# The low part of h made on GpSimd one projection later, h one batch sooner, and VectorE's order around it, in a graph layer of 64 batches

## The chip, the cores and the metric

One core of one Trainium2 chip. The metric is the device time of one execution in microseconds (us), the median of 3 runs. Engine names in the profile: PE is TensorE's matmul, PEld its weight load, DVE is VectorE, ACT is ScalarE, POOL is GpSimd, SP is SyncE, which issues the DMAs.

## The reference, cut to what matters

The input x has 64 batches of 128 rows and 1024 nodes (float32). h is the row-wise layer norm of x with negative values set to zero. From the mean of h over all batches an adjacency of 1024 x 1024 is made (cosine similarity plus Gumbel noise, symmetrised, weighted by common neighbours, normalised by the degrees); call it Wn. Then for each batch:

```python
xw  = jnp.einsum('nbt,to->nbo', xp, weight)          # projection: 128 x 128 weight
out = jnp.einsum('sd,sbt->dbt', Wn, xw) + bias       # 1024 x 1024 product
x   = x + jnp.transpose(out, (1, 2, 0))
```

The per-batch part is some 75% of the time, and the change lies in it.

## The kernel before, in words

The first 165 us or so compute statistics, the mean, the adjacency and its weights. After that 64 batches go through in 32 pairs p = 0 to 31; pair p works on batches 2p and 2p+1 and prepares batches 2p+2 and 2p+3.

A batch b is prepared thus. ScalarE makes h (L651) from x and copies it as f16 into `h_hi` (L655; both in `high_fixed(b)`). GpSimd makes the remainder `h_lo = h - h_hi` (L585, `low_h(b)`). TensorE projects with three groups of products per node block (L1514 to L1516, `project(b)`, 24 matmuls of 128 columns) into PSUM and raises `y_done`. VectorE scales that from PSUM into `z` (L1075, `scale_y(b)`). There is one buffer for h, and two each for h_hi and h_lo, taken in turn.

The product with Wn is a Strassen-Winograd scheme. VectorE makes sums S1 to S4 of blocks of z (L1090 to L1102, `add_left`), ScalarE rounds each left operand to f16 (L696, `high_left`), VectorE makes the remainder (L1113, `low_left`), and TensorE runs the products P1, P7, P6, P5, P3, P4 (L1541), 12 matmuls of 512 columns each: high by high, high by low, low by high. From pair 2 on two pairs form a couple, an even one and an odd one, which share product P2 through seven quarter products Q1 to Q7 (L1574; 6 matmuls of 256 columns each). There are 15 couples, pairs 2 and 3 up to 30 and 31.

TensorE's order within a couple: even pair P1, Q1, P7, P6, projection of 2p+2, Q2, P5, projection of 2p+3, P3, P4; odd pair P1, Q6, Q7, P7, P6, projection, Q5, P5, projection, Q4, Q3, P3, P4. The products share few PSUM banks, so other engines empty them between: ScalarE copies bank A after P1 (`keep_u1`, L718), after P6 (`keep_u2`, L724) and after P5 (`keep_u4`, L730). VectorE adds Q1 to it (`add_q1`, L1167), and Q2 waits for that sum; it seeds bank E (`seed_e`, L1190), adds Q6, Q7 and Q5 (L1174, L1176, L1182, L1184), sums and scales C22 (`sum_c22`, L1214 from PSUM and L1216 in SBUF), scales C12 and C21 (`scale_c`, L1198) and C11 (`scale_c11`, L1204), and adds bias and x (`add_x`, L1228, 1024 wide, all in SBUF), after which SyncE stores the batch and loads another one into the place of its x. The next pair's P1 waits until `scale_c` with P3 has emptied bank A (`c12_ready`), its P7 until `sum_c22` has emptied bank D.

Every engine runs its own list, written out by hand, strictly in order; they meet only by semaphores. On GpSimd the list from batch 4 on is `low_h(b)` alone, which waits for h_hi of its batch. On ScalarE each pair p begins with `high_fixed(2p+2)`, then `keep_u1`, `high_fixed(2p+3)`, `keep_u2`, the rounding of the next pair's P1 and P2 (or A22's quarter, `high_a22`), `keep_u4`, in even pairs `high_sums` (L702), and last `high_next`: the rounding for P7, P5, P6, P3, P4. VectorE's lists are `even_pair` and `odd_pair`.

Of the kernel before, what the change touches and what calls it, by code (L numbers as in the profile page):

```python
# [59 lines left out]
def gnn_program(nc, x, weight, bias, gumbel, out):  # L60
# [22 lines left out]
    with ExitStack() as ctx:  # L83
# [167 lines left out]
        def first_slot(p):  # L251

            return p % 2
# [259 lines left out]
        def _(pool):  # L513
# [68 lines left out]
            def low_h(b, parity):  # L582

                pool.wait_ge(h_hi_ready, b - 1)
                pool.tensor_tensor(h_lo[:, parity], h[:], h_hi[:, parity], ALU.subtract).then_inc(h_lo_ready, 1)  # L585
# [7 lines left out]
                                   pattern=[[-1, P]], channel_multiplier=1).then_inc(nmask_ready, 1)  # L593

            for b in range(4, B):
                low_h(b, b % 2)

        @block.scalar
        def _(act):
# [57 lines left out]
            def high_fixed(b):  # L657
                high_h(b, b // XB + 1, b // G, b % G, b % XB)
# [39 lines left out]
            def high_sums(p):  # L698

                act.wait_ge(quarter_sums_ready, 4 * couple(p) + 4)  # L700
                act.wait_ge(q_done, all_q(p))
                act.copy(left_q[:, 0, 0:4], z_q[:]).then_inc(sums_hi_ready, 1)  # L702
# [108 lines left out]
            def high_next(p, kinds):  # L811
                for k in kinds:
                    high_left(p + 1, k)

            high_next(0, HI_ORDER[2:])
            for p in range(1, PAIRS - 1):
                high_fixed(2 * p + 2)
                keep_u1(p)
                high_fixed(2 * p + 3)
                keep_u2(p)  # L820
                high_left(p + 1, P1)
                if even_of_couple(p):
                    high_a22(p + 1)
                else:
                    high_left(p + 1, P2)
                keep_u4(p)
                if even_of_couple(p):
                    high_sums(p + 1)
                high_next(p, HI_ORDER[2:])
            keep_u1(PAIRS - 1)  # L830
            keep_u2(PAIRS - 1)
# [3 lines left out]
        def _(dve):  # L835
# [233 lines left out]
            def scale_y(b):  # L1069
                dve.wait_ge(y_done, b + 1)  # L1070
                if b % 2:
                    of = z[:, A21:A22 + 1]
                else:
                    of = z[:, A11:a12_place(b // 2) + 1:a12_place(b // 2)]
                dve.tensor_tensor(of.rearrange("p e (c n) -> p e c n", n=P),  # L1075
                                  y_bank(b).rearrange("p (e c n) -> p e c n", c=KS, n=P),
                                  dinv_rows.rearrange("p (e c) n -> p e c n", c=KS), ALU.mult).then_inc(y_ready, 1)
# [26 lines left out]
            def low_left(p, k):  # L1104

                parity = p % 2
                dve.wait_ge(left_hi_ready, left_count(p, k, HI_ORDER))
                if p == 0:
                    dve.scalar_tensor_tensor(out=left[:, parity, k, 1], in0=z[:, LEFT[k]], scalar=live_inv[:, 0:1],
                                             in1=left[:, parity, k, 0], op0=ALU.mult,  # L1110
                                             op1=ALU.subtract).then_inc(left_lo_ready, 1)
                else:
                    dve.tensor_tensor(left[:, parity, k, 1], z[:, place_in_z(p, LEFT[k])], left[:, parity, k, 0],  # L1113
                                      ALU.subtract).then_inc(left_lo_ready, 1)

            def add_quarters(p):

                first, second = (z[:, a12_place(p - 1), w] for w in ACROSS)
                other, last = (z[:, a12_place(p), w] for w in ACROSS)
                n = 4 * couple(p)  # L1120
                dve.wait_ge(y_ready, (p - 2) * 2 + 1)
                dve.wait_ge(sums_hi_ready, couple(p))
                dve.tensor_tensor(z_q[:, QS1], other, last, ALU.add).then_inc(quarter_sums_ready, 1)
                dve.tensor_tensor(z_q[:, QS3], first, other, ALU.subtract).then_inc(quarter_sums_ready, 1)
                dve.wait_ge(quarter_sums_ready, n + 1)
                dve.tensor_tensor(z_q[:, QS2], z_q[:, QS1], first, ALU.subtract).then_inc(quarter_sums_ready, 1)
                dve.wait_ge(quarter_sums_ready, n + 3)
                dve.tensor_tensor(z_q[:, QS4], second, z_q[:, QS2], ALU.subtract).then_inc(quarter_sums_ready, 1)
# [7 lines left out]
            def low_a22(p):  # L1136

                dve.wait_ge(a22_hi_ready, couple(p) + 1)
                dve.wait_ge(y_ready, (p - 2) * 2 + 1)
                dve.tensor_tensor(left_q[:, 1, QA22], z[:, a12_place(p), W4:H], left_q[:, 0, QA22],  # L1140
                                  ALU.subtract).then_inc(a22_lo_ready, 1)
# [53 lines left out]
            def scale_c(p, k, which, slot, m, ready):  # L1195

                dve.wait_ge(product_done, done_count(p, k))
                dve.tensor_tensor(half(slot, m), bank(which), dinv_row[:, m * H:m * H + H], ALU.mult).then_inc(ready, 1)  # L1198

            def scale_c11(p):  # L1200

                dve.wait_ge(q_done, q_count(p, Q4 if odd_of_couple(p) else Q3))
                first_free(p)
                dve.tensor_tensor(half(first_slot(p), 0), c11_bank(p), dinv_row[:, 0:H], ALU.mult).then_inc(c11_ready, 1)  # L1204
# [5 lines left out]
            def sum_c22(p):  # L1210
                dve.wait_ge(u4_ready, p + 1)
                if p:
                    dve.wait_ge(result_stored[2], p * 16)
                dve.tensor_tensor(half(2, 1), u4[:], bank(BANK_D), ALU.add).then_inc(c22_summed, 1)  # L1214
                dve.wait_ge(c22_summed, p + 1)
                dve.tensor_tensor(half(2, 1), half(2, 1), dinv_row[:, H:N], ALU.mult).then_inc(c22_ready, 1)  # L1216

            def add_x(e, p, cols_=slice(0, N)):

                slot = 2 if e else first_slot(p)  # L1220
                if e:
                    dve.wait_ge(c22_ready, p + 1)
                    if cols_.start == 0:
                        dve.wait_ge(c21_ready, p + 1)
                else:
                    dve.wait_ge(c11_ready, p + 1)
                    dve.wait_ge(c12_ready, p + 1)
                dve.scalar_tensor_tensor(out=result[:, slot, cols_], in0=result[:, slot, cols_], scalar=bias_sb[:, 0:1],  # L1228
                                         in1=x2[(2 * p + e) % XB][:, cols_], op0=ALU.add,
                                         op1=ALU.add).then_inc(result_ready[e], 1)  # L1230
# [73 lines left out]
            def even_pair(p):  # L1304

                add_q1(p)
                seed_e(p)
                scale_y(2 * p + 2)
                low_left(p + 1, P1)
                add_quarters(p + 1)  # L1310
                sum_c22(p)
                scale_y(2 * p + 3)
                low_a22(p + 1)
                low_sums(p + 1)
                add_left(p + 1, S3)
                first_free(p)
                scale_c(p, P3, BANK_A, first_slot(p), 1, c12_ready)
                add_left(p + 1, S1)
                add_left(p + 1, S2)
                add_left(p + 1, S4)  # L1320
                low_left(p + 1, P7)
                low_left(p + 1, P6)
                scale_c(p, P4, BANK_E, 2, 0, c21_ready)
                low_left(p + 1, P5)
                low_left(p + 1, P3)
                low_left(p + 1, P4)
                add_x(1, p)

            def odd_pair(p):

                add_q6_q7(p)
                seed_e(p)
                scale_y(2 * p + 2)
                add_q5(p)
                low_left(p + 1, P1)
                low_left(p + 1, P2)
                sum_c22(p)
                scale_y(2 * p + 3)
                add_left(p + 1, S3)
                add_left(p + 1, S1)  # L1340
                add_left(p + 1, S2)
                add_left(p + 1, S4)
                first_free(p)
                scale_c(p, P3, BANK_A, first_slot(p), 1, c12_ready)
                scale_c11(p - 1)
                scale_c11(p)
                low_left(p + 1, P7)
                add_x(0, p - 1)
                add_x(0, p)
                low_left(p + 1, P6)  # L1350
                scale_c(p, P4, BANK_E, 2, 0, c21_ready)
                low_left(p + 1, P5)
                low_left(p + 1, P3)
                low_left(p + 1, P4)
                add_x(1, p)

            def last_pair(p):

# [359 lines left out]
```

## Time and profile before

| | us |
|---|---|
| median of 3 runs (856.73 to 857.57) | 857.47 |
| the profiled execution | 855.36 |
| its span, first to last instruction | 853.6 |
| PE busy | 801.2 (94%) |
| DVE busy | 791.7 (93%) |
| ACT busy | 466.3 (55%) |
| POOL busy | 214.7 (25%) |

The span is about 1.8 us shorter than that execution's time, and the execution 2.1 us shorter than the median. Busy time on DVE includes time in which an instruction has been issued and is held up. In the timeline a row merges neighbouring instructions of one kind; the brackets at its end give the idle time of the engine before it and what ended it.

### The profile page before, as it was taken

To read this page: it belongs to the slowest core of one execution; us is meant where nothing else is said; L and a number is where in the kernel's file an instruction comes from. 1 tells how busy PE (TensorE), PEld (TensorE's weight loads), DVE (VectorE), ACT (ScalarE), POOL (GpSimd) and SP (SyncE) were. 2 spreads that over 40 slices of the span, in tenths; PEclk is the share of its full clock that TensorE was granted. 3 is DMA by queue.
4 is the path that set the end of the run, shared out by engine and by line. 5 is a ranking of instruction groups with operands and counts; after the bars stand their busy time and mean duration, and the time that the engine had idled before them with its cause. 6 is when DMAs were issued, how large, how long until landed. Compare 5 with 4: busy or idle time off the path is not lost.

```text
span 853.6 us, 13435 instructions
## 1 busy us (share of the span) xinstructions
PE 801.2 (94%) x5027; PEld 445.6 (52%) x5027; DVE 791.7 (93%) x1158; ACT 466.3 (55%) x625; POOL 214.7 (25%) x233
## 2 busy tenths in 40 slices
PE   2999989999899999999999999999999999999997
PEld 1444564535555555555555555555555555555554
DVE  6999787998999999999999999999999999999996
ACT  3999658984454545454545454545454545454531
POOL 3777560002121212121212121212121212121210
PEclk9999999999999999999999999999999999999999
DMA  9999920023123131314131414141414141414012
GB/s 344 420 420 423 424 89 2 2 98 106 68 72 127 71 127 69 130 67 132 64 134 63 137 59 139 58 141 55 143 54 145 51 148 50 149 50 149 25 75 98
DMA packets 29103, 110.50 MB, mean 129 GB/s; under 512 B 2920, under 2 KB 3056, under 8 KB 28016
## 3 DMA queue, kind: packets, MB, share of 16 engines
q1 hardware_dynamic: 28896, 109.66, 34.7%
q8 instruction: 40, 0.66, 0.3%
q14 instruction: 23, 0.19, 0.1%
q10 hardware_dynamic: 144, 0.00, 0.0%
HBM read 76.09 MB, written 33.56 MB: 128 GB/s over the span
## 4 chain that ended last, share of the span: by engine, by line
PE 46%; DVE 42%; issue 5%; ACT 4%; POOL 2%; DMA 1%; SPq 0%; DVEq 0%; ACTq 0%; POOLq 0%
PE ps L1541 35%; DVE result L1228 10%; DVE left L1113 8%; PE ps L1574 5%; DVE halves L882 4%; DVE halves L874 4%; DVE result L1198 2%; DVE z L1075 2%; POOL noise L573 2%; PE ps L1514 2%; PE ps L1516 2%; PE ps L1515 2%; DVE result L1214 1%; DVE z L1099 1%; DVE result L1216 1%
## 5 line engine op out<-in xcount | busy, mean ns | idle before, releaser
L1541 PE MATMUL ps<-right,left 128*128 128x512 f16 x2328 | 518.5, 379 | 2.6 <-ACT u L730 0.7
L1541 PEld LDWEIGHTS ps<-right,left 128*128 128x128 f16 x2328 | 226.5, 98 | 258.4 <-DVE result L1198 3.6
L585 POOL TENSOR_TENSOR h_lo<-h,h_hi 128x1024 f16<-128x1024 f32 x62 | 136.9, 2207 | 557.0 <-ACT h_hi L655 557.0
L696 ACT CAST left<-z 128x512 f16<-128x512 f32 x202 | 120.1, 617 | 209.1 <-DVE z L1090 99.3
L1113 DVE TENSOR_TENSOR left<-z,left 128x512 f16<-128x512 f32 x202 | 158.9, 823 | 11.2 <-ACT left L696 10.9
L1228 DVE SCALAR_TENSOR_TENSOR result<-result,bias_sb,x 128x1024 f32<-128x1024 f32 (+1 forms) x65 | 135.3, 2099 | 0.2
L651 ACT ACTIVATE h<-x,norms 128x1024 f32<-128x1024 f32 x62 | 76.9, 1240 | 44.2 <-POOL h_lo L585 43.9
L1514 PE MATMUL ps<-w_hi,h_hi 128*128 128x128 f16 x496 | 86.3, 219 | 0.0
L1515 PE MATMUL ps<-w_lo,h_hi 128*128 128x128 f16 x496 | 86.3, 219 | 0.0
L1516 PE MATMUL ps<-w_hi,h_lo 128*128 128x128 f16 x496 | 86.3, 219 | 0.0
L1397 PE MATMUL ps<-x_most,ident 128*128 128x512 f32 x166 | 74.6, 611 | 11.9 <-ACT x_most L613 11.9
L1075 DVE TENSOR_TENSOR z<-ps,dinv_y 128x1024 f32<-128x1024 f32 x60 | 72.9, 1215 | 0.0
L655 ACT CAST h_hi<-h 128x1024 f16<-128x1024 f32 x62 | 64.8, 1046 | 2.0
L613 ACT ACTIVATE x_most<-x_most,norms 128x1024 f32<-128x1024 f32 x56 | 64.9, 1227 | 1.6 <-POOL norms L557 1.6
L1397 PEld LDWEIGHTS ps<-x_most,ident 128*128 128x128 f32 x166 | 32.2, 196 | 53.6 <-issue 37.7
L1574 PE MATMUL ps<-right,left_q 128*128 128x256 f16 x450 | 56.5, 273 | 0.0
L1514 PEld LDWEIGHTS ps<-w_hi,h_hi 128*128 128x128 f16 x496 | 48.5, 98 | 7.4 <-issue 0.2
L1515 PEld LDWEIGHTS ps<-w_lo,h_hi 128*128 128x128 f16 x496 | 48.5, 98 | 7.2
L1516 PEld LDWEIGHTS ps<-w_hi,h_lo 128*128 128x128 f16 x496 | 48.5, 98 | 0.0
L1574 PE MATMUL ps<-right,left 128*128 128x256 f16 x180 | 24.7, 273 | 24.5 <-DVE ps L1167 24.5
L1574 PEld LDWEIGHTS ps<-right,left_q 128*128 128x128 f16 x450 | 42.8, 98 | 8.1
L1198 DVE TENSOR_TENSOR result<-ps,dinv_row 128x512 f32<-128x512 f32 x66 | 44.9, 681 | 0.0
(177 smaller groups left out, 810.8 us busy)
## 6 DMA issues: line engine op xcount, KB each, us to landing
x<-in_x_dram SPq DMA_DIRECT2D x64, 512.0 KB, 4.2
out_dram<-result SPq DMA_DIRECT2D x63, 512.0 KB, 2.8
x_most<-in_x_dram SPq DMA_DIRECT2D x27, 1024.0 KB, 17.9
x_most<-in_L_gnn_gumbel_dram SPq DMA_DIRECT2D x8, 1024.0 KB, 20.9
x_end<-in_x_dram SPq DMA_DIRECT2D x4, 1024.0 KB, 19.4
x_most<-in_x_dram SPq DMA_DIRECT2D x2, 256.0 KB, 3.3
x_most<-in_x_dram SPq DMA_DIRECT2D x1, 512.0 KB, 6.1
dinv_row<-dinv_dram SPq DMA_DIRECT2D x1, 512.0 KB, 4.2
```

Source lines behind the costliest of these rows:

```text
L585: pool.tensor_tensor(h_lo[:, parity], h[:], h_hi[:, parity], ALU.subtract).then_inc(h_lo_ready, 1)
L651: act.activation(h[:], x2[slot][:], ACT.Relu, scale=scale, bias=shift).then_inc(h_ready, 1)
L696: act.copy(left[:, parity, k, 0], z[:, place_in_z(p, of)]).then_inc(left_hi_ready, 1)
L1075: dve.tensor_tensor(of.rearrange("p e (c n) -> p e c n", n=P), y_bank(b).rearrange("p (e c n) -> p e c n", c=KS, n=P), dinv_rows.rearrange ...
L1113: dve.tensor_tensor(left[:, parity, k, 1], z[:, place_in_z(p, LEFT[k])], left[:, parity, k, 0], ALU.subtract).then_inc(left_lo_ready, 1)
L1228: dve.scalar_tensor_tensor(out=result[:, slot, cols_], in0=result[:, slot, cols_], scalar=bias_sb[:, 0:1], in1=x2[(2 * p + e) % XB][:, col ...
L1397: return pe.matmul(ps[:, SUM, HALVES[half]], ident[:], x1(g)[:, q, HALVES[half]], start=(g == 0 and q == 0), stop=stop)
L1514: pe.matmul(out_, h_hi[:, e, node], w_hi[:], start=True, stop=False)
L1515: pe.matmul(out_, h_hi[:, e, node], w_lo[:], start=False, stop=False)
L1516: mm = pe.matmul(out_, h_lo[:, e, node], w_hi[:], start=False, stop=True)
L1541: mm = pe.matmul(bank(BANK[k]), left[:, p % 2, k, left_part, i * P:i * P + P], right[:, right_half, i, RIGHT[k]], start=(k in OPENS and n ...
L1574: mm = pe.matmul(out_, left_quarter(p, q, left_part)[:, i * P:i * P + P], right_of(q, right_half, i), start=(q == Q1 and n == 0 and i == 0 ...
```

## The change

GpSimd: `low_h(b)` from batch 5 on also waits until b projections are done, that is, until batch b-1 has been projected. ScalarE: the h of batch 2p+4 is made in pair p, ahead of `high_next`, and no longer at the beginning of pair p+1; h of the odd batch stays after `keep_u1`. VectorE: the same instructions in another order in even and odd pairs. TensorE's and SyncE's lists are as before.

```diff
             for b in range(4, B):
+                if b >= 5:
+                    pool.wait_ge(y_done, b)
                 low_h(b, b % 2)
...
             high_next(0, HI_ORDER[2:])
+            high_fixed(4)
             for p in range(1, PAIRS - 1):
-                high_fixed(2 * p + 2)
                 keep_u1(p)
                 high_fixed(2 * p + 3)
                 keep_u2(p)
...
                 if even_of_couple(p):
                     high_sums(p + 1)
+                if p < PAIRS - 2:
+                    high_fixed(2 * p + 4)
                 high_next(p, HI_ORDER[2:])
...
                 add_q1(p)
                 seed_e(p)
                 scale_y(2 * p + 2)
+                add_quarters(p + 1)
                 low_left(p + 1, P1)
-                add_quarters(p + 1)
-                sum_c22(p)
+                low_a22(p + 1)
                 scale_y(2 * p + 3)
-                low_a22(p + 1)
+                add_left(p + 1, S3)
                 low_sums(p + 1)
-                add_left(p + 1, S3)
                 first_free(p)
                 scale_c(p, P3, BANK_A, first_slot(p), 1, c12_ready)
+                sum_c22(p)
                 add_left(p + 1, S1)
                 add_left(p + 1, S2)
+                low_left(p + 1, P7)
                 add_left(p + 1, S4)
-                low_left(p + 1, P7)
+                scale_c(p, P4, BANK_E, 2, 0, c21_ready)
+                add_x(1, p)
                 low_left(p + 1, P6)
-                scale_c(p, P4, BANK_E, 2, 0, c21_ready)
                 low_left(p + 1, P5)
                 low_left(p + 1, P3)
                 low_left(p + 1, P4)
-                add_x(1, p)
...
                 sum_c22(p)
+                scale_c11(p - 1)
                 scale_y(2 * p + 3)
                 add_left(p + 1, S3)
                 add_left(p + 1, S1)
                 add_left(p + 1, S2)
-                add_left(p + 1, S4)
                 first_free(p)
                 scale_c(p, P3, BANK_A, first_slot(p), 1, c12_ready)
-                scale_c11(p - 1)
                 scale_c11(p)
+                add_left(p + 1, S4)
                 low_left(p + 1, P7)
                 add_x(0, p - 1)
-                add_x(0, p)
+                scale_c(p, P4, BANK_E, 2, 0, c21_ready)
                 low_left(p + 1, P6)
-                scale_c(p, P4, BANK_E, 2, 0, c21_ready)
+                add_x(1, p)
                 low_left(p + 1, P5)
                 low_left(p + 1, P3)
+                add_x(0, p)
                 low_left(p + 1, P4)
-                add_x(1, p)
```

## Rows read from the trace of the kernel before

**Rows 1.** Two lines of the page: busy time by engine, TensorE's granted clock by slice.

```profile
PE 801.2 (94%) x5027; PEld 445.6 (52%) x5027; DVE 791.7 (93%) x1158; ACT 466.3 (55%) x625; POOL 214.7 (25%) x233
PEclk9999999999999999999999999999999999999999
```

**Rows 2.** One couple in the view by windows: stretch, length, busy time by engine.

```profile
477.63:520.42 42.79, 41.20 (x282) 23.57 (x283) 40.74 (x53) 21.35 (x29) 8.76 (x4) 1.00 0.28 99
```

**Rows 3.** The line L1167 (`add_q1`): all its instructions, and who waited for them.

```profile
L1167 DVE TENSOR_TENSOR ps<-u,ps x15: 415/415/422, 220.4 to 819.5; 128x256 f32<-128x256 f32 x15
...
  PEld ps L1574: 27.0, 15
```

**Rows 4.** Timeline of PE and PEld, from an odd pair's P3 to the next Q2.

```profile
503.72 7.93 PE L1541 MATMUL ps<-right,left 128*128 128x512 f16 x36
511.49 0.82 PE L1574 MATMUL ps<-right,left 128*128 128x256 f16 x6
512.15 5.34 PE L1541 MATMUL ps<-right,left 128*128 128x512 f16 x24
517.33 0.22 PE L1514 MATMUL ps<-w_hi,h_hi 128*128 128x128 f16 x1
...
520.41 0.55 PEld L1574 LDWEIGHTS ps<-right,left 128*128 128x128 f16 x6 [1.76 <-DVE ps L1167]
```

**Rows 5.** Timeline of POOL: the start of the stretch, then one couple.

```profile
191.54 3.31 POOL L585 TENSOR_TENSOR h_lo<-h,h_hi 128x1024 f16<-128x1024 f32 x1 [61.36 <-ACT h_hi L655]
...
492.79 2.13 POOL L585 TENSOR_TENSOR h_lo<-h,h_hi 128x1024 f16<-128x1024 f32 x1 [17.90 <-ACT h_hi L655]
497.40 2.13 POOL L585 TENSOR_TENSOR h_lo<-h,h_hi 128x1024 f16<-128x1024 f32 x1 [2.49 <-ACT h_hi L655]
510.68 2.13 POOL L585 TENSOR_TENSOR h_lo<-h,h_hi 128x1024 f16<-128x1024 f32 x1 [11.15 <-ACT h_hi L655]
515.30 2.38 POOL L585 TENSOR_TENSOR h_lo<-h,h_hi 128x1024 f16<-128x1024 f32 x1 [2.49 <-ACT h_hi L655]
```

**Rows 6.** Timeline of DVE in the same couple.

```profile
492.84 3.15 DVE L1228 SCALAR_TENSOR_TENSOR result<-result,bias_sb,x 128x1024 f32<-128x1024 f32 x1
...
497.91 0.70 DVE L1190 TENSOR_TENSOR ps<-u,ps 128x512 f32<-128x512 f32 x1 [0.86 <-ACT u L724]
498.52 1.22 DVE L1075 TENSOR_TENSOR z<-ps,dinv_y 128x1024 f32<-128x1024 f32 x1
...
503.22 1.22 DVE L1075 TENSOR_TENSOR z<-ps,dinv_y 128x1024 f32<-128x1024 f32 x1
504.47 0.69 DVE L1090 TENSOR_TENSOR z<-z 128x512 f32<-128x512 f32 x1
505.08 0.68 DVE L1096 TENSOR_TENSOR z<-z 128x512 f32<-128x512 f32 x1
505.80 0.69 DVE L1099 TENSOR_TENSOR z<-z 128x512 f32<-128x512 f32 x1
...
509.53 4.36 DVE L1228 SCALAR_TENSOR_TENSOR result<-result,bias_sb,x 128x1024 f32<-128x1024 f32 x2
...
515.02 3.81 DVE L1113 TENSOR_TENSOR left<-z,left 128x512 f16<-128x512 f32 x3
518.75 1.27 DVE L1228 SCALAR_TENSOR_TENSOR result<-result,bias_sb,x 128x1024 f32<-128x1024 f32 x1
519.95 0.41 DVE L1167 TENSOR_TENSOR ps<-u,ps 128x256 f32<-128x256 f32 x1
```

**Rows 7.** Timeline of ACT in the same couple.

```profile
505.19 3.19 ACT L696 CAST left<-z 128x512 f16<-128x512 f32 x5 [3.34 <-DVE z L1090]
...
509.56 1.04 ACT L655 CAST h_hi<-h 128x1024 f16<-128x1024 f32 x1
...
517.53 0.59 ACT L724 COPY u<-ps 128x512 f32<-128x512 f32 x1 [2.30 <-PE ps L1541]
```

**Rows 8.** One line of the page's part on DMA issues: size, us to landing.

```profile
x<-in_x_dram SPq DMA_DIRECT2D x64, 512.0 KB, 4.2
```

## The prediction, on record before the result

> **What bounds the kernel now.** I read the page's busy times first: PE 94% and DVE 93%, the clock at 9 in every slice, so the upper of its two levels throughout [rows 1]. Two engines so near to full need the wait between them. The view by windows shows that a couple repeats with a period of 42.79 us, of which DVE is busy 40.74 [rows 2]. The waits show one place where TensorE loses time: Q2 waits for `add_q1` (L1167), 15 times, 27.0 us on the weight loads [rows 3]. The timeline shows one such wait: projection 2p+2 is through at 518.65 (the load at 520.41 less its idle 1.76), Q2 begins at 520.41 [rows 4]. Elsewhere PE runs from item to item. So a couple without that wait lasts 42.79 - 1.76 = 41.03 us.
>
> Why is `add_q1` late? It stands last behind a queue of VectorE work that has no gap from 515.02 to 519.95 [rows 6]. In that work some durations are wrong. `add_x` takes 1.27 alone and 3.15 at 492.84; a pair of them takes 4.36 at 509.53, not 1.20 + 1.27; three L1113 take 3.81 at 515.02, not 2 x 0.60 + 0.68 = 1.88 [rows 6]. Each time GpSimd began a low part of h within it or just before it: 492.79, 510.68, 515.30 [rows 5]. VectorE loses 1.88, 1.89 and 1.93, 5.7 in a couple. At 492.84 it is held until 495.99 - 1.27 = 494.72, which is 1.93 after GpSimd's start. The fourth low part, at 497.40 to 499.53, covers L1190 and L1075, which read PSUM, and they take 0.70 and 1.22, as elsewhere: nothing lost [rows 5, 6]. So VectorE's work with both inputs in SBUF is held up; its work from PSUM is not.
>
> **The change, part by part.** I set tau = 0 at the end of projection 2p+2 in the even pair and give PE no stall, to see whether VectorE keeps up. From [rows 4]: a product is 7.77 / 3 = 2.59 (503.72 to 511.49 is three), six quarter matmuls 0.66, a projection 518.65 - 517.33 = 1.32. So Q2 runs at 0, P5 ends at 3.24, projection 2p+3 at 4.58, P3 at 7.17, P4 at 9.76, P1 at 12.35, Q6 and Q7 at 13.66, P6 at 18.84, projection 2p+4 at 20.18, Q5 at 20.83, P5 at 23.42, projection 2p+5 at 24.76, Q4 and Q3 at 26.07, P3 at 28.66, P4 at 31.25, Q1 at 34.5, P6 at 39.7, the next projection at 41.03. VectorE's steps from start to start: 0.60 for 512 elements, 0.72 if it needs its predecessor (505.08 to 505.80), 0.4 for 256 (L1167's 0.41), 1.20 for `add_x`, 1.25 from `scale_y` to an S3 that needs it (503.22 to 504.47) [rows 6]. The signal from PE to another engine costs 0.20 (P6 ends 517.33, the copy starts 517.53) [rows 4, 7].
>
> *GpSimd's new wait, even pair.* `low_h(2p+3)` now starts at 0.2, with h_hi ready since about -4 (made after P1 of this pair). It lasts 2.13 [rows 5], ends at 2.33, and projection 2p+3 needs it at 3.24: 0.9 to spare. Behind it on GpSimd is only the next low part; behind that wait ScalarE's next h, wanted at 4.9, and the projection. VectorE meanwhile does `seed_e` (after the copy of P6, from -0.4) and `scale_y` (0.2 to 1.4), both from PSUM; `add_quarters` follows at 1.43 and is held to 0.2 + 1.93 = 2.13: 0.7 lost.
>
> *h one batch sooner, even pair.* On ScalarE: copy of P5 from 3.44, `high_sums`, then h and h_hi of 2p+4 (1.27 + 1.04), done at 7.2. GpSimd would start at 7.3; VectorE runs `low_sums` (L1134, 1024 wide, so 1.22 as L1075) from 6.65 to 7.87, so it starts near 7.8. Then come `scale_c` P3 (7.8) and L1214 (8.4), from PSUM, and L1216 at 9.1 is held to about 9.7: 0.6 lost. What hides the 2.3 us moved into ScalarE is its idle time before `high_next`, 3.34 in [rows 7]; if that were gone, P7's high part would come 2.3 later, at 9.4 instead of 7.1, and P7 needs it at 13.66. The edit issues no DMA. The x of that batch is loaded after an `add_x` that is 12 us or more earlier, and lands 4.2 after its issue [rows 8].
>
> *Odd pair.* `low_h(2p+5)` from 20.4 to 22.5, wanted at 23.42: 0.9 to spare. VectorE does `scale_y` (20.4) and `add_q5` (21.5), then L1113 at 22.3: nothing lost. ScalarE copies P5 at 23.62 and makes h of 2p+6; h_hi starts at 25.4 and GpSimd 1.12 later (509.56 to 510.68), at 26.5 [rows 5, 7]. VectorE: `sum_c22` at 24.2, then `scale_c11` of the even pair, which waits for Q3: 26.27; `scale_y` 26.87; S3 would start at 28.12 and is held to 26.5 + 1.93 = 28.44: 0.3 lost. Then S1 29.04, S2 29.76, `scale_c` P3 30.36 to 31.04. P1 of the next pair wants bank A at 31.25. That is the thinnest place, 0.2 to spare. Bounds: if GpSimd began just ahead of S3, that would be held 1.93 and P1 would stall 28.12 + 1.93 - 28.44 - 0.2 = 1.4 per couple; if it began much sooner, nothing, and 0.3 more would be spare. I take no stall, as the walk gives it.
>
> *VectorE's order, remainder.* `scale_c11`, S4, L1113, `add_x`, `scale_c`, L1113, `add_x`, two L1113, `add_x`, L1113 from 30.96 are eleven steps with three of 1.20, so 8.4: `add_q1` at 39.4 and done at 39.8, 1.2 ahead of Q2. In the even pair `scale_c` P3 is done at 8.5 (P1 needs it at 9.76) and the list ends at 18.1, idle until 20.2. So VectorE's cost is 40.74 - 5.7 + 1.6 = 36.6 busy of 41.03. Stores and loads keep SyncE's order: `store` of the odd batch now waits behind that of the even one, as `add_x(0, p)` comes last and ends at 38.8 (before: 513.89, which is 4.8 ahead of 518.65, so 36.2). Result slot 2 is next written at 8.4 of the next couple, 10 us later, and a transfer of this size takes 4.2 [rows 8]. No cost.
>
> *Start and tail.* Pair 1 keeps VectorE's order, but h of batch 6 comes sooner, so a low part meets S3 ahead of `scale_c`. Its cost lies between 0 and one hold, 1.93; I take 0.4. The tail after the last Q2 has no low part of h and keeps its order: no change.
>
> *Sum.* 27.0 us of waits go, 0.4 comes back: 26.6. The profiled execution would take 855.36 - 26.6 = 828.8 (span 853.6 to 827.0). The median stood 2.1 above that execution: 857.47 - 26.6 = **831 us**.
>
> *A rule against it.* GpSimd's spare 0.9 holds if it gets in at once. At 191.54 a low part took 3.31, 1.18 more than 2.13; at 515.30 only 0.25 more [rows 5]. In the Trainium skill, page "SBUF — State Buffer", section "Who interferes with whom", whichever of the two engines issues first keeps the shared ports for its whole instruction and the other blocks until it finishes. By that rule GpSimd would wait for no more than the running instruction, under 0.7, and never stall the projection; the 1.18 at 191.54 is more than any 512-wide one lasts, so the trace shows that several can go ahead. By either the sum stays, as the new start falls on work from PSUM.
>
> **The rivals.**
> A. *A small stall stays* at the c12 handover (P1) or at a projection. For: 0.2 and 0.9 spare are walked, not shown. Against: the same handover in the even pair has 1.2. At 0.3 per couple, 15 x 0.3 = 4.5: 836. With the bound 1.4: 21, so 852.
> B. *VectorE is held as before.* The low parts meet other SBUF work, because ScalarE's h comes late or VectorE drifts ahead of the windows. Then 5.7 stays lost and `add_q1` stays late: 857. Against: the starts now hang on the same events (`y_done`) as `scale_y`.
> C. *The new wait becomes the stall (slower).* If `seed_e` and `scale_y` did keep GpSimd out, the even low part would begin at 1.4, and if as at 191.54 the four operations of `add_quarters` went ahead too, at 3.0; it ends at 5.1, 1.9 late; in the odd pair it begins behind `add_q5` and two L1113, at 23.4, and ends at 25.5, 2.1 late. 4.0 - 1.76 = 2.2 per couple: 857 + 15 x 2.2 = 890. It decides against the change once the two delays exceed 0.9 + 0.9 + 1.76. Against: at 497.40 GpSimd ran its plain 2.13 through both [rows 5, 6].
>
> **How the numbers follow.** Main forecast 66% (829.5 to 833.5); A 24%, mostly below 842; B 5%; C 5%. The range 829 to 840 leaves out the upper part of A, B and C, under 20%. Two tenths of a per cent, 1.7 us, is about what a measurement can tell from no change. Faster by more: main, and nearly all of A, 0.90; within: B and a little of A, 0.05; slower: C, 0.05.
>
> **What would show it.** L1167 no longer ends a wait of PE; windows of a couple at 41.0; every POOL row plain 2.13, low parts just after a projection; `add_x` at 1.27 everywhere; L1216, S3 and `add_quarters` alone held, by 0.3 to 0.7; DVE busy near 36.6 per couple. Wrong if PE waits for L1198 (A), for h_lo at L1516 or L1514 (C), or if L1167 still ends its waits (B).

## The result and the profile after

The changed kernel takes 829.65 us (median of 4 runs, 829.37 to 830.59) against 857.1 for the kernel before (4 runs): a ratio of 0.968, 95% interval 0.967 to 0.970. A second series on another occasion gave 829.56. The profiled execution took 829.37, its span 827.3 against 853.6.

The page of the kernel after, busy times, clock and two of its groups (columns: busy, mean ns of one, idle before):

```profile
PE 799.5 (97%) x5024; PEld 445.4 (54%) x5027; DVE 743.5 (90%) x1158; ACT 461.8 (56%) x625; POOL 217.6 (26%) x233
PEclk9999999999999999999999999999999999999999
L1232 DVE SCALAR_TENSOR_TENSOR result<-result,bias_sb,x 128x1024 f32<-128x1024 f32 (+1 forms) x65 | 83.9, 1293 | 1.8
L1117 DVE TENSOR_TENSOR left<-z,left 128x512 f16<-128x512 f32 x202 | 133.7, 693 | 0.9 <-ACT left L698 0.7
```

The clock is as in [rows 1]. The mean of `add_x` (now L1232) is 1.29 us; before it was 2.10, from the page of the kernel before:

```profile
L1228 DVE SCALAR_TENSOR_TENSOR result<-result,bias_sb,x 128x1024 f32<-128x1024 f32 (+1 forms) x65 | 135.3, 2099 | 0.2
```

An unheld one takes 1.27, so these 65 instructions now go by almost unheld. DVE lost 48 us of busy time without one instruction less.

One couple of the kernel after, in the view by windows (columns as in [rows 2]):

```profile
511.09:552.11 41.02, 41.02 (x285) 23.46 (x283) 37.39 (x53) 21.03 (x30) 8.93 (x4) 1.00 0.31 104
```

41.02 us, and PE is busy in all of it. Only two waits of the per-batch part still reach PE, both at its start. A third one stands in every couple, ahead of an even pair's P1, and is a wait of the weight load alone: PE runs on without a gap. The timeline of PEld:

```profile
209.12 2.27 PEld L1545 LDWEIGHTS ps<-right,left 128*128 128x128 f16 x12 [0.88 <-DVE result L1202]
219.32 0.55 PEld L1578 LDWEIGHTS ps<-right,left 128*128 128x128 f16 x6 [0.43 <-DVE ps L1171]
...
496.72 2.28 PEld L1545 LDWEIGHTS ps<-right,left 128*128 128x128 f16 x12 [0.31 <-DVE result L1202]
```

L1171 is `add_q1`: it ended 27.0 us of waits in 15 places [rows 3], and now ends 0.43 in one.

The timeline of POOL in one couple, to set beside [rows 5]:

```profile
485.92 2.14 POOL L585 TENSOR_TENSOR h_lo<-h,h_hi 128x1024 f16<-128x1024 f32 x1 [10.56 <-PE ps L1520]
492.06 2.13 POOL L585 TENSOR_TENSOR h_lo<-h,h_hi 128x1024 f16<-128x1024 f32 x1 [4.01 <-ACT h_hi L657]
506.75 2.13 POOL L585 TENSOR_TENSOR h_lo<-h,h_hi 128x1024 f16<-128x1024 f32 x1 [12.56 <-PE ps L1520]
513.84 2.53 POOL L585 TENSOR_TENSOR h_lo<-h,h_hi 128x1024 f16<-128x1024 f32 x1 [4.96 <-ACT h_hi L657]
```

The odd batches' low parts are now released by the projection (L1520), the even ones by h_hi. What VectorE does meanwhile, from its timeline:

```profile
485.87 1.23 DVE L1079 TENSOR_TENSOR z<-ps,dinv_y 128x1024 f32<-128x1024 f32 x1
...
493.62 1.12 DVE L1094 TENSOR_TENSOR z<-z 128x512 f32<-128x512 f32 x1
...
495.98 0.68 DVE L1202 TENSOR_TENSOR result<-ps,dinv_row 128x512 f32<-128x512 f32 x1
...
504.98 0.42 DVE L1171 TENSOR_TENSOR ps<-u,ps 128x256 f32<-128x256 f32 x1
506.06 0.70 DVE L1194 TENSOR_TENSOR ps<-u,ps 128x512 f32<-128x512 f32 x1 [0.66 <-ACT u L726]
506.71 1.23 DVE L1079 TENSOR_TENSOR z<-ps,dinv_y 128x1024 f32<-128x1024 f32 x1
507.97 1.20 DVE L1127 TENSOR_TENSOR z_q<-z 128x256 f32<-128x256 f32 x1
...
515.62 1.31 DVE L1220 TENSOR_TENSOR result<-result,dinv_row 128x512 f32<-128x512 f32 x1
```

Work from PSUM (L1079, 1.23) runs beside GpSimd at its usual length. A held instruction is one that has been issued and cannot go on. Held are the first of `add_quarters` (1.20 for 0.42), L1220 (1.31 for 0.69) and S3 (L1094, 1.12 for 0.69), each by a part of a low part and not by a whole one.

### The profile page after: what moved, and what is told of

Same layout as the page of the kernel before. It is cut to its first block, busy times and chain, and to the rows that moved or that the text cites. A ratio compares the mean times of both kernels' runs of the same rounds, so it can differ in the third digit from the quotient of the medians.

```text
span 827.3 us, 13491 instructions
## 1 busy us (share of the span) xinstructions
PE 799.5 (97%) x5024; PEld 445.4 (54%) x5027; DVE 743.5 (90%) x1158; ACT 461.8 (56%) x625; POOL 217.6 (26%) x233
## 4 chain that ended last, share of the span: by engine, by line
PE 81%; DVE 12%; ACT 4%; issue 2%; DMA 1%; SPq 0%; POOL 0%; DVEq 0%; ACTq 0%; POOLq 0%
PE ps L1545 59%; PE ps L1578 8%; DVE halves L886 4%; DVE halves L878 4%; PE ps L1518 3%; PE ps L1520 3%; PE ps L1519 3%; PE ps L1466 1%; PE ps L1401 1%; DMA x_most<-in_x_dram 1%; ACT edges_t L757 1%; DVE mean_var L888 1%; ACT weights L745 1%; ACT x_most L615 1%; PE ps L1486 1%
## 5 line engine op out<-in xcount | busy, mean ns | idle before, releaser
L585 POOL TENSOR_TENSOR h_lo<-h,h_hi 128x1024 f16<-128x1024 f32 x62 | 139.4, 2249 | 533.5 <-PE ps L1520 335.1
L1117 DVE TENSOR_TENSOR left<-z,left 128x512 f16<-128x512 f32 x202 | 133.7, 693 | 0.9 <-ACT left L698 0.7
L1520 PE MATMUL ps<-w_hi,h_lo 128*128 128x128 f16 x496 | 86.3, 219 | 0.0
L1232 DVE SCALAR_TENSOR_TENSOR result<-result,bias_sb,x 128x1024 f32<-128x1024 f32 (+1 forms) x65 | 83.9, 1293 | 1.8
L1079 DVE TENSOR_TENSOR z<-ps,dinv_y 128x1024 f32<-128x1024 f32 x60 | 73.3, 1222 | 1.4 <-PE ps L1520 0.5
L726 ACT COPY u<-ps 128x512 f32<-128x512 f32 x32 | 18.7, 586 | 82.3 <-PE ps L1545 82.3
L1194 DVE TENSOR_TENSOR ps<-u,ps 128x512 f32<-128x512 f32 x32 | 22.3, 696 | 31.7 <-ACT u L726 31.7
L1520 PEld LDWEIGHTS ps<-w_hi,h_lo 128*128 128x128 f16 x496 | 48.5, 98 | 0.0
```

Of the source, the lines that this page charges most:

```text
L1520: mm = pe.matmul(out_, h_lo[:, e, node], w_hi[:], start=False, stop=True)
```

## The experiments

Each ran beside the kernel before on the same chip. The theory: VectorE's work with both inputs in SBUF and GpSimd's low part exclude each other; the change puts the low parts where VectorE reads PSUM, and TensorE then gets `add_q1` in time.

**What holds VectorE.** The kernel before with nothing reordered, GpSimd writing zeros instead of reading h and h_hi:

```diff
-                pool.tensor_tensor(h_lo[:, parity], h[:], h_hi[:, parity], ALU.subtract).then_inc(h_lo_ready, 1)
+                pool.memset(h_lo[:, parity], 0.0).then_inc(h_lo_ready, 1)
```

> The kernel before with each low part of h replaced by a fill with zeros of the same size (h_hi and h are not read by GpSimd, the low part of h is left out of the result); all orders and waits as before. Theory (VectorE is held because both engines read SBUF): no add_x and no L1113 is held, add_q1 comes in time, a couple lasts 41.03 us: 829 to 832 with no reordering at all. Rival (what holds VectorE is GpSimd's write, or the order): the holds stay, 840 to 857.

Measured: 827.69 us, ratio 0.965 (0.964 to 0.967), 1.3 below the range of the theory; the rival is out. The span of the profiled execution is 826.9. In the stretch from 300 to 815 us no PE wait is left. Its POOL and DVE timelines, where they overlap in `add_x`:

```profile
498.14 0.95 POOL L585 MEMSET h_lo<- 128x1024 f16 x1 [13.75 <-ACT h_hi L655]
502.02 0.95 POOL L585 MEMSET h_lo<- 128x1024 f16 x1 [2.93 <-ACT h_hi L655]
...
497.00 2.47 DVE L1228 SCALAR_TENSOR_TENSOR result<-result,bias_sb,x 128x1024 f32<-128x1024 f32 x2
...
502.40 1.28 DVE L1228 SCALAR_TENSOR_TENSOR result<-result,bias_sb,x 128x1024 f32<-128x1024 f32 x1
```

Two `add_x` take 2.47 with GpSimd writing among them, where [rows 6] had 4.36. So VectorE's old order was sound; what made it late was what GpSimd did at the same time. The fill differs from the low part in two things: it reads nothing, and it is shorter (0.95 for 2.13). The length does not explain it, as a hold of 0.95 would still show in these durations, and none does.

**The wait alone.**

```diff
             for b in range(4, B):
+                if b >= 5:
+                    pool.wait_ge(y_done, b)
                 low_h(b, b % 2)
```

> GpSimd's new wait alone; ScalarE's and VectorE's lists as before. Theory (VectorE's work in SBUF is held while GpSimd makes a low part, and only the hold that falls between the odd pair's list and add_q1 costs TensorE anything): of the three holds of a couple just the one of the odd batch's low part moves, out of the three L1113 ahead of add_q1 and onto seed_e and scale_y, which read PSUM. add_q1 then ends 1.93 us sooner, 518.43 instead of 520.36 in the couple shown before, against the projection's end at 518.65. The other two holds stay (3.8 us of VectorE per couple), PE no longer waits for L1167: 831, at most 834. Rival (the gain comes from the earlier h and VectorE's new order): the wait alone gives nothing, 857, or costs.

Measured: 840.39, ratio 0.981 (0.980 to 0.983). The larger part of the gain, 16.2 of 27, but the expectation of 831 to 834 missed. A couple lasts (804.2 - 218.8) / 14 = 41.81. Timelines of PEld, POOL, DVE and ACT of that kernel, at the two places where PE waits and at the cause:

```profile
491.36 2.27 PEld L1543 LDWEIGHTS ps<-right,left 128*128 128x128 f16 x12 [0.70 <-ACT u L726]
511.76 0.55 PEld L1576 LDWEIGHTS ps<-right,left 128*128 128x128 f16 x6 [0.22 <-DVE ps L1169]
...
485.15 3.25 POOL L585 TENSOR_TENSOR h_lo<-h,h_hi 128x1024 f16<-128x1024 f32 x1 [13.05 <-ACT h_hi L657]
...
485.14 1.28 DVE L1230 SCALAR_TENSOR_TENSOR result<-result,bias_sb,x 128x1024 f32<-128x1024 f32 x1
...
488.50 1.24 ACT L653 ACTIVATE h<-x,norms 128x1024 f32<-128x1024 f32 x1 [3.00 <-POOL h_lo L585]
...
490.73 0.58 ACT L726 COPY u<-ps 128x512 f32<-128x512 f32 x1
```

The other direction of the same exclusion: an `add_x` (485.14, 1.28 long) had begun as GpSimd came at 485.15, so the low part took 3.25 instead of 2.13. At the same place in the kernel before GpSimd came first, at 492.79, and `add_x` followed at 492.84 and was held [rows 5, 6]: a shift of 0.06 us turned the roles round. ScalarE's next h waited for that low part (one buffer for h), and behind that h stands the copy of P6 (L726) that P5 waits for. I had counted only what VectorE loses.

**The same with the even batches' low part made harmless.**

```diff
-                pool.tensor_tensor(h_lo[:, parity], h[:], h_hi[:, parity], ALU.subtract).then_inc(h_lo_ready, 1)
+                if b > 4 and parity == 0:
+                    pool.memset(h_lo[:, parity], 0.0).then_inc(h_lo_ready, 1)
+                else:
+                    pool.tensor_tensor(h_lo[:, parity], h[:], h_hi[:, parity], ALU.subtract).then_inc(h_lo_ready, 1)
```

> GpSimd's new wait alone, as in the run that gave 840.4, and the even batches' low parts replaced by a fill with zeros (their low part of h is left out of the result). In that run a couple lasted 41.81 us: P5 of the odd pair waited 0.58 for ScalarE's copy L726, which stood behind an h that waited for a low part that had itself waited 1.1 for a running add_x; Q2 waited 0.2. Theory: with the even low parts neither waiting nor holding, both waits go: 829 to 832. Rival (L726 is late for another reason): stays near 840.

Measured: 828.47, ratio 0.967 (0.965 to 0.968), half a microsecond below what was expected; no wait of PE between 300 and 815 us but 0.3 in all. So with the wait in place for the odd batches, what is left over comes from the even batches' low part. The fill is both undelayed and 1.2 us shorter, and this run does not separate the two; but at the same place in the kernel before a low part of its plain 2.13 (492.79) left PE no wait, so the delay of 1.12 is the likely cause.

**The wait and the earlier h, VectorE's order as before** (the diffs for GpSimd and ScalarE, not the one for VectorE).

> The new wait and h one batch sooner, VectorE's order as before. Theory: the even batch's low part now begins 7 to 8 us after the even pair's Q2 and 1.6 us after projection 2p+5 in the odd pair, and meets S3 (L1090) ahead of scale_c P3 (L1198) in both pairs. In the even pair L1198 ended 0.1 us ahead of P1 and is held 1.9: a stall of about 1.8; in the odd pair about 0.5. 2.3 a couple in place of 1.76: 855 to 866, slower than the wait alone by 24 or more. Rival (an earlier h only gives slack): 831.

Measured: 864.16, ratio 1.009 (1.007 to 1.011): slower than before, and inside what the theory gave. Its PEld, POOL and DVE timelines:

```profile
405.05 2.27 PEld L1545 LDWEIGHTS ps<-right,left 128*128 128x128 f16 x12 [2.06 <-DVE result L1202]
427.26 2.27 PEld L1545 LDWEIGHTS ps<-right,left 128*128 128x128 f16 x12 [1.03 <-DVE result L1202]
...
401.38 2.47 POOL L585 TENSOR_TENSOR h_lo<-h,h_hi 128x1024 f16<-128x1024 f32 x1 [5.45 <-ACT h_hi L657]
...
401.78 2.61 DVE L1094 TENSOR_TENSOR z<-z 128x512 f32<-128x512 f32 x1
404.32 0.68 DVE L1202 TENSOR_TENSOR result<-ps,dinv_row 128x512 f32<-128x512 f32 x1
```

S3 is held (2.61 for 0.69), the emptying of bank A behind it comes late, and P1 waits. On top of the wait the earlier h costs 24 us until VectorE's order makes room for it; alone it was not run.

**VectorE's order alone** (its part of the diff; GpSimd and ScalarE as before).

> VectorE's new order alone; GpSimd without the new wait, h as late as before. Theory: the low parts begin at the old places, so three holds of 1.9 us stay, two of them ahead of add_q1, and the new order has put one more scaling (L1204) behind a wait for Q3: add_q1 ends some 2.6 us after the projection, instead of 1.76: 857 to 870, no gain. Rival (the order itself brings the gain): near 831.

Measured: 846.59, ratio 0.988 (0.986 to 0.991). Neither: a gain of 10, where I expected none. Its POOL and DVE timelines:

```profile
509.94 3.91 POOL L585 TENSOR_TENSOR h_lo<-h,h_hi 128x1024 f16<-128x1024 f32 x1 [12.93 <-ACT h_hi L655]
516.34 2.13 POOL L585 TENSOR_TENSOR h_lo<-h,h_hi 128x1024 f16<-128x1024 f32 x1 [2.49 <-ACT h_hi L655]
...
509.38 1.28 DVE L1228 SCALAR_TENSOR_TENSOR result<-result,bias_sb,x 128x1024 f32<-128x1024 f32 x1
510.58 1.28 DVE L1113 TENSOR_TENSOR left<-z,left 128x512 f16<-128x512 f32 x2
511.78 3.15 DVE L1228 SCALAR_TENSOR_TENSOR result<-result,bias_sb,x 128x1024 f32<-128x1024 f32 x1
```

Ahead of `add_q1` one `add_x` is held, not two instructions: the even low part waited 1.78 for VectorE, so the odd one came at 516.34, past `add_q1`, onto work from PSUM. I had kept GpSimd's starts fixed while VectorE's order changed; they depend on it. A couple lasts 42.14, still 1.1 more than 41.03. In its trace four weight loads wait per couple: 0.40 for `add_q1`; twice 0.32 for ScalarE's copy L724, behind an h that waited 2.00 and 3.60 for a low part; and 0.50 for the copy L718, behind the h that the changed kernel makes sooner. With h sooner (the next run) no wait for L718 is left.

**The changed kernel without the wait.**

```diff
             for b in range(4, B):
-                if b >= 5:
-                    pool.wait_ge(y_done, b)
                 low_h(b, b % 2)
```

> The changed kernel without GpSimd's new wait (h sooner and VectorE's new order kept). Theory: the odd batch's low part begins as soon as its h_hi is there, 4 us ahead of the projection's end, at the L1113 and add_x that stand before add_q1, and holds them 1.2 to 1.9; add_q1 had 1.1 to spare (504.98 + 0.42 against 506.51), so PE waits about 0.8 a couple: 841, between 836 and 843. Rival (the wait does nothing that the order does not do): 830.

Measured: 843.56, ratio 0.985 (0.983 to 0.986), half a microsecond above the 843 at which my range ended. Its timelines of POOL, DVE and PEld show the one hold ahead of `add_q1` and the wait that it leaves:

```profile
510.47 2.77 POOL L585 TENSOR_TENSOR h_lo<-h,h_hi 128x1024 f16<-128x1024 f32 x1 [8.29 <-ACT h_hi L655]
...
511.17 3.15 DVE L1230 SCALAR_TENSOR_TENSOR result<-result,bias_sb,x 128x1024 f32<-128x1024 f32 x1
...
515.31 0.55 PEld L1576 LDWEIGHTS ps<-right,left 128*128 128x128 f16 x6 [0.76 <-DVE ps L1169]
```

So the wait is worth 14 us on top of the other two parts. The couples account for 14 x 0.76 = 10.6 of them. The rest stands at the first Q2, which `add_q1` lets go only after 2.14 us of idle PE, and in what follows it. Here are that Q2 and P5, and the 4 us from 221 on in the view by windows (columns as in [rows 2]), then the same Q2 in the kernel before:

```profile
221.16 1.46 PE L1576 MATMUL ps<-right,left 128*128 128x256 f16 x6 [2.14 <-DVE ps L1169]
222.41 3.80 PE L1543 MATMUL ps<-right,left 128*128 128x512 f16 x12
221.00:225.00 4.00, 3.84 (x14) 1.88 (x15) 3.93 (x9) 0.93 (x2) 0.00 (x0) 0.57 0.56 188
...
220.88 0.83 PE L1574 MATMUL ps<-right,left 128*128 128x256 f16 x6 [2.16 <-DVE ps L1167]
221.55 2.75 PE L1541 MATMUL ps<-right,left 128*128 128x512 f16 x12
```

The granted clock is 0.57 there, mostly the lower of its two levels, and the two items take 1.46 and 3.80 where they took 0.83 and 2.75: 1.7 us more. In the profiled execution of the kernel before, about the same idle time passed with the clock at 1.00.

**How thin the bank A handover is.**

```diff
-                scale_c(p, P3, BANK_A, first_slot(p), 1, c12_ready)
                 scale_c11(p)
+                scale_c(p, P3, BANK_A, first_slot(p), 1, c12_ready)
                 add_left(p + 1, S4)
```

> The changed kernel, in the odd pair scale_c of P3 behind scale_c11(p), one step of 0.60 us later. It sizes the thinnest place: L1202 ended at 496.66 and P1 began at 496.74. Theory: of 0.60 all but 0.08 to 0.15 becomes a wait of PE in each of 14 couples: 6.5 to 7.5 us, 836 to 837.5. Rival (P1's own high parts or the next copies bound it later, so there is hidden spare): under 832.

Measured: 837.42, ratio 0.977 (0.976 to 0.979): 7.8 more than the changed kernel, for one step of 0.60 us in the odd pairs. PEld waits 0.91 for L1202 there, where it waited 0.31. The 7.8 over 14 couples are 0.56 each, so of the 0.60 only 0.04 was to spare.

**How much the new wait leaves to spare** (the semaphore's declaration is left out).

```diff
+                if b > 4 and parity:
+                    pool.tensor_tensor(h_lo[:, parity], h[:], h_hi[:, parity], ALU.subtract).then_inc(low_again, 1)
+                    pool.wait_ge(low_again, (b - 3) // 2)
                 pool.tensor_tensor(h_lo[:, parity], h[:], h_hi[:, parity], ALU.subtract).then_inc(h_lo_ready, 1)
```

> The changed kernel with each odd batch's low part made twice in a row (the same result). It sizes what the new wait leaves to spare ahead of projections 2p+3 and 2p+5. Theory: the low part ends 2.13 to 2.2 later; 0.9 or less is spare (506.75 + 2.13 = 508.88 against the projection at 509.75), so PE waits 1.2 to 1.4 at each, 2.4 to 2.8 a couple, 15.5 couples: 867 to 873, slower than before. Rival (more is spare than the trace shows, or the holds it adds cost more): under 850, or over 880.

Measured: 875.44, ratio 1.021 (1.020 to 1.023), above the 873 at which my theory ended. P5 begins at 484.95 and would end at 487.54; the projection begins at 489.04, 1.50 late; in the odd pair 506.63 + 2.59 = 509.22 against 510.98, 1.76 late. 3.26 a couple. In the even pair the second low part ends at 488.93, 2.26 after the first one's end at 486.67; the projection is 1.50 late, so 0.76 was to spare, not 0.9. In the odd pair the second low part also waited for a running L1121 (2.45). Its PE and POOL timelines:

```profile
489.04 0.22 PE L1522 MATMUL ps<-w_hi,h_hi 128*128 128x128 f16 x1 [1.33 <-issue]
510.98 0.22 PE L1522 MATMUL ps<-w_hi,h_hi 128*128 128x128 f16 x1 [1.60 <-issue]
...
484.54 2.13 POOL L587 TENSOR_TENSOR h_lo<-h,h_hi 128x1024 f16<-128x1024 f32 x1 [13.24 <-PE ps L1524]
486.75 2.18 POOL L589 TENSOR_TENSOR h_lo<-h,h_hi 128x1024 f16<-128x1024 f32 x1
508.43 2.45 POOL L589 TENSOR_TENSOR h_lo<-h,h_hi 128x1024 f16<-128x1024 f32 x1
```

The wait is put down to "issue", since the profile does not name it; the low part's end at 488.93 and the start at 489.04 do.

**The last two waits.** In pair 1 the emptying of bank A ahead of S1; two sums moved from pair 1 into pair 2:

```diff
@@ single_pair
-                add_left(p + 1, S1)
                 scale_c(p, P3, BANK_A, first_slot(p), 1, c12_ready)
+                add_left(p + 1, S1)
...
-                sum_right_quarters(QT2)
-                sum_right_quarters(QT4)
@@ even_pair
                 sum_c22(p)
+                if p == FIRST_COUPLED:
+                    sum_right_quarters(QT2)
+                    sum_right_quarters(QT4)
```

> The changed kernel once more, beside the next one on the same chip: 829.7, as before.

> The changed kernel with its last two waits of PE in the per-batch part taken out: in pair 1 scale_c of P3 goes ahead of S1 (P1 of pair 2 waited 0.9 for it, as S1 was held by batch 6's low part), and the two right quarter sums QT2 and QT4 move from before the first add_q1 into pair 2 behind sum_c22 (the first Q2 waited 0.4). Theory: both waits go, 1.3 less: the span falls from 827.3 to 826.0 and the time to 828.4. Rival (the waits come back at the next product, since VectorE's work is only moved): 829.7.

Measured in the same series: 829.56 for the changed kernel (ratio 0.969, 0.967 to 0.970) and 828.58 for this one (0.968, 0.966 to 0.969). Both waits are gone from its trace and the last Q2 begins 0.72 sooner (792.96 against 793.68), but the two intervals overlap: a gain of about 0.7 us, where I expected 1.3, that the times do not prove. I had added up the waits of the weight loads (0.88 and 0.43); on the matmuls the same two are 0.39 and 0.26, together 0.65.

## Why the prediction was right, and where its steps were off

*The bound and the sum.* Predicted 831, measured 829.65. The removed waits were 27.0 and the couple's length without them 41.03; it is 41.02. The span fell by 26.3, the sum said 26.6. That 831 is 1.35 too high comes of two errors against each other. The profiled execution took 829.37, 0.6 more than the sum's 828.8; and the median stands 0.3 above it, where I carried over the 2.1 of the kernel before. With 829.65 against a lower end of 829.5 the main range was only just met.

What those 2.1 were, I had not asked. Of 23 executions of the kernel before beside the experiments, the seven with a mean granted clock of 0.998 or 0.999 took 855.03 to 856.09 us; of the sixteen at 0.994 to 0.996, fifteen took 856.25 to 857.92 and one 855.36. The one profiled belongs to the quick ones (0.999). A fall of the clock behind the first Q2's wait of over 2 us, as in the run without GpSimd's wait (1.7 us), would fit that. The changed kernel has 0.26 of idle PE in place of that wait, so the fall would go with it, and some 1.7 us of the 27.4 that the median gained would not come from the couples. This is inferred, as those executions have no trace.

*The walk.* Taking the start of Q2 as tau = 0 (506.51 here, and 41.02 less, 465.49, for the odd pair before it), the timeline after sits on it:

| step | walked | measured |
|---|---|---|
| odd batch's low part, even pair | 0.2 | 0.24 |
| `add_quarters` issued | 1.43 | 1.46 |
| even batch's low part, even pair, issued | 7.3 | 7.33 |
| the same, really begun | 7.8 | 7.73 |
| L1216 (now L1220) issued | 9.1 | 9.11 |
| odd batch's low part, odd pair | 20.4 | 20.43 |
| even batch's low part, odd pair | 26.5 | 26.57 |
| S3 issued | 28.12 | 28.13 |
| `scale_c` P3, odd pair, start | 30.36 | 30.49 |
| `add_q1` issued | 39.4 | 39.49 |

"Really begun" is the issue plus what the row is longer than 2.13, here 0.40. I had listed "every POOL row plain 2.13" among the signs, against my own walk: every fourth row is 2.53, as it should be. VectorE's list of the even pair ended at 18.4 and not 18.1, and `seed_e`, which I had left out of "idle until 20.2", came at 19.73; neither costs anything.

*Terms that were mis-sized.* The holds sum to 0.78 + 0.62 + 0.43 = 1.8 in the rows above and 0.13 more at a pair of L1117, 1.9 against 1.6. DVE's busy time per couple is 37.39 against 36.6; the holds account for 0.3 of that, the other half microsecond I did not assign. The spare ahead of P1 was 496.74 - 496.66 = 0.1 by the trace and 0.04 by the run with the late handover, not 0.2, since `scale_c` began 0.13 later than walked. Ahead of the projection it was 0.76, not 0.9: I counted a signal of 0.20 at one end, and there are two, 0.24 from PE to GpSimd and 0.11 back (488.93 to 489.04). The start gave back 0.65 on the matmuls, against 0.4 taken; behind the first of its two waits is a held S1 of pair 1 (2.62 at 205.85), which I had named as S3.

*The rivals.* A stayed near: with one step of 0.60 more it would have been 837, as the run with the late handover shows. B fell, since the low parts met their windows in every couple. C fell, as the low part ran its plain 2.13 through `seed_e` and `scale_y`; its threshold of about 0.9 was really 0.76. Two low parts in a row take it to 875, slower than before.

*The rule that stood against it.* I had set the Trainium skill's page "SBUF — State Buffer", section "Who interferes with whom", against the 1.18 at 191.54. The run with VectorE's order alone shows the larger case: a wait of 1.78 in which, after the `add_x` that was running, two more L1113 went ahead before GpSimd got in; the third instruction was then held. By the rule GpSimd would have begun when that `add_x` ended, at 510.66; it began at 511.72. Here rule and measurement differ, and the measurement decides. The same section says that two SBUF inputs on VectorE contend with a GpSimd instruction that reads SBUF and not with one that only writes it. By that rule the zero fill holds nothing, and the trace agrees: 2.47 for two `add_x`.

*What the prediction did not say.* It does not say which part brings what. The three parts are not a sum: the wait alone 16, VectorE's order alone 10, wait and earlier h together 8 slower, order and earlier h 13 to 14 faster, all three 27. To the order alone the earlier h adds 3: in those two traces the waits for the copies L718 and L724 go (0.50, 0.32 and 0.32 a couple), while the one for `add_q1` grows from 0.40 to 0.76. The wait and the order without the earlier h were not run together, so what the earlier h is worth in the final kernel stays open. My expectations for the first two missed (831 to 834, 857 to 870), both for one reason: a shift of one engine's work moves the start of the other's.

## What to carry to other kernels

When an instruction on VectorE has two lengths in one profile, look what GpSimd does at that moment before reordering anything. Tie the GpSimd instruction to the same event as VectorE work that reads PSUM (here the end of a projection) rather than to the earliest moment its data are there: in this kernel an earlier start gave 843.6, the tied one 829.7. And walk the new order against the bounding engine's own clock, with the partner's starts recomputed each time; the thinnest handover it shows (0.1 us) is the one to test.

## What the runs showed of the hardware that I had not expected

GpSimd does not always get in at the end of the instruction that is running. Its delay, taken as what its row is longer than 2.13, was 0.25 at 515.30 [rows 5] with a row of L1113 under way, 1.12 behind one `add_x` (485.15), and 1.78 with an `add_x` and two L1113 (509.94 in the run with VectorE's order alone). I found no rule for when VectorE's next instruction passes first, and no run was made to find one; it stays open. VectorE, once held, began 1.9 to 2.0 us after GpSimd's real start in every row shown here, whatever the instruction.
